# Row sums moved behind the low parts, and exponents by chunk of keys in the last four steps

## The chip, the core and the metric

The kernel runs on one core of a Trainium2 chip. The time is device microseconds of one execution; the kernel before was run three times, and its median is 1180.52 us (1179.24 to 1181.24). The engines in the text are PE (TensorE: matmuls and transposes; PEld are its weight loads), DVE (VectorE), ACT (ScalarE), POOL (GpSimd) and SP (SyncE, which issues most of the DMAs).

## What is computed

One layer of a Perceiver: 8 batches of 64 latent tokens (512 wide) attend to 1601 context tokens each (384 wide) with 16 heads of 32, then a mixture of eight experts follows. The self-attention between them has a value part of no width (`HD - ROPE` is 0), so it adds nothing. The change lies in the softmax of the cross-attention.

```python
def _L0_xattn_ref(query, key, value, Wq, bq, Wk, bk, Wv, bv, Wo, bo):
    q = (query @ Wq + bq).reshape(B, Nq, 16, 32).transpose(0, 2, 1, 3)
    k = (key @ Wk + bk).reshape(B, Nk, 16, 32).transpose(0, 2, 1, 3)
    v = (value @ Wv + bv).reshape(B, Nk, 16, 32).transpose(0, 2, 1, 3)
    attn = jnp.einsum('bhqd,bhkd->bhqk', q, k) * SCALE
    attn = jax.nn.softmax(attn, axis=-1)
    out = jnp.einsum('bhqk,bhkd->bhqd', attn, v)
    return out.transpose(0, 2, 1, 3).reshape(B, Nq, 512) @ Wo + bo

x = x + _L0_xattn_ref(_layernorm(x), ctx_768, ctx_768, ...)
x = x + _L0_attn_ref(_layernorm(x), ...)        # adds zero
x = x + _L0_ffn_ref(_layernorm(x), ...)         # router, top 2 of 8 experts
```

## The kernel before

**Stages.** A first stage (to about 68 us) normalises the tokens, makes the queries and projects keys and values of batch 0. Then come 8 batches of 8 steps. A step handles two heads of one batch: 2 x 64 queries fill the 128 partitions, and the 1601 keys stand in four chunks of 384, 384, 384 and 449 columns, one PSUM bank each. The first seven rounds are a hardware loop whose body is steps 1 to 7 of batch b and step 0 of batch b+1; the last batch's steps 1 to 7 stand behind it, written out. Then come the output projection, the router and the loop over the experts' blocks (to the end).

**High and low parts.** Most fp32 operands are used as two parts, a rounded high part, cast by ACT, and the rest, a subtraction on DVE. So every PSUM result that is used again is read twice, first by ACT, then by DVE. `pt_mix` holds both parts of the turned exponents, `k_mix` and `v_mix` those of the projected keys and values.

**One step, in its engines' order.** Each engine runs its own list, in order; semaphores tie the lists together.

- PE: scores of the four chunks, high and low query part (L1464, L1465); the context product of the step before (L1426, 13 matmuls); three units of a projection job for the next half batch (two of keys, one of values; L417 to L419); 13 transposes of the exponents (L1483) into the banks that held the scores; the job's two or three other units, of values. In step 0 it also spreads the reciprocal sums of the batch before (L1438).
- DVE: the maximum of each chunk (`mx`, L1082) and of the four (`negmax`, L1085); the context of the step before out of PSUM (`pv_high`, `pv_low`, `ot_raw`); low parts of the first three units (`k_mix` L987, `v_mix` L994); the sum of the two partial row sums (`total`, L1094); the low parts of the turned exponents, chunk by chunk (`pt_mix`, L1098), with two reciprocals (`rinv_all`, L1106) behind chunk 0; in step 0 the normalising product of the batch before (L1048); low parts of the other units (`v_mix`).
- ACT: two exponents, one over the chunks 0 to 2 (1152 columns, L767) and one over chunk 3 (449, L770), each with its row sum in a column of `rowsum`; high parts of the first three units (`k_mix` L727, `v_mix` L732); high parts of the turned exponents (`pt_mix`, L778); high parts of the other units.

**The waits that matter here.** The scores of a chunk wait until the low part of the same bank has been taken in the step before (`pt_split`). The transposes wait for `exp_done` (the first of them for the first exponents, those of chunk 3 for the second), `total` waits for both exponents, the reciprocals for `total_ready`. The sums are used once a batch: behind the context of step 7 a matmul turns `rinv_all` (L1430, waiting on `diag_ready`).

**The last batch's steps 4 to 7** have no job. In steps 4 and 5, 12 matmuls whose result nobody reads (L1415) stand where the job's first units were, in steps 6 and 7 the output projection of a tile (12 matmuls of three passes); 5 more unread matmuls stand behind the transposes.

Exponents and sums as they stand on DVE before:

```python
dve.wait_ge(exp_done, 2 * n + 2)
nc.vector.tensor_reduce(total[:], rowsum[:], AX.X, ALU.add).then_inc(total_ready, 1)
for c in range(CHUNKS):
    dve.wait_ge(pt_high, CHUNKS * n + c + 1)
    ...
    if c == 0:
        dve.wait_ge(total_ready, n + 1)
        ...
```

Of the kernel before, what the change touches and what calls it, by code (L numbers as in the profile page):

```python
# [25 lines left out]
ALU = mybir.AluOpType  # L26
# [12 lines left out]
def bass_perceiver_layer_kernel(nc, x, ctx_t, wq, bq_t, wk, bk_t, wv, bv_t, wo, bo, router_w, router_b,  # L39
# [62 lines left out]
    with ExitStack() as stack:  # L102
# [27 lines left out]
        rowsum = sb("rowsum", [P, 2], F32)  # L130
# [266 lines left out]
        def rows_of(t):  # L397
            return P if t < KT - 1 else KLAST

# [303 lines left out]
        def _(act):  # L703
# [60 lines left out]
            def step(b, s, before, last=False):  # L764
                act.wait_ge(negmax_ready, STEPS * b + s + 1)
                w = KEY0[FULL]
                nc.scalar.activation(probs[:, 0:w].rearrange("p (c k) -> p c k", c=FULL),  # L767
                                     ps[:, SCORE_BANK:SCORE_BANK + FULL, 0:KEYS[0]], ACT.Exp,
                                     bias=negmax[:, 0:1], accum_out=rowsum[:, 0:1]).then_inc(exp_done, 1)
                nc.scalar.activation(probs[:, w:NK], ps[:, SCORE_BANK + FULL, 0:KEYS[FULL]], ACT.Exp,  # L770
                                     bias=negmax[:, 0:1], accum_out=rowsum[:, 1:2]).then_inc(exp_done, 1)
# [154 lines left out]
        def _(dve):  # L926
# [151 lines left out]
            def softmax(b, s, before, last=False):  # L1078
# [14 lines left out]
                dve.wait_ge(exp_done, 2 * n + 2)  # L1093
                nc.vector.tensor_reduce(total[:], rowsum[:], AX.X, ALU.add).then_inc(total_ready, 1)  # L1094
                for c in range(CHUNKS):
                    dve.wait_ge(pt_high, CHUNKS * n + c + 1)
                    m = CHUNK_TILES[c]
                    nc.vector.tensor_tensor(pt_mix[:, TILE0[c]:TILE0[c] + m, 1, :],  # L1098
                                            ps[:, SCORE_BANK + c, 0:m * P].rearrange("p (t r) -> p t r", t=m),
                                            pt_mix[:, TILE0[c]:TILE0[c] + m, 0, :].bitcast(F32),  # L1100
                                            ALU.subtract).then_inc(pt_split, 1)
                    if c == 0:
                        dve.wait_ge(total_ready, n + 1)
                        for h in range(2):
                            rows = slice(h * HALF, (h + 1) * HALF)
                            part = nc.vector.reciprocal(rinv_all[rows, h, s:s + 1], total[rows, :])  # L1106
                        part.then_inc(diag_ready, 1)
# [251 lines left out]
        def _(pe):  # L1359
# [94 lines left out]
            def step(b, s, before, last_batch=False):  # L1454
# [22 lines left out]
                for c in range(CHUNKS):  # L1477
                    if c == 0 or c == FULL:
                        pe.wait_ge(exp_done, 2 * n + (1 if c == 0 else 2))
# [212 lines left out]
```

## Time and profile before

| | |
|---|---|
| median of 3 runs | 1180.52 us (1179.24 to 1181.24) |
| the profiled execution | 1178.61 us, its span 1176.8 us |
| mean granted TensorE clock | 0.993 |
| busy PE, PEld, DVE, ACT, POOL | 1134.3, 1081.3, 980.9, 728.4, 499.8 us |
| one batch in the loop | 92.4 us |
| the last batch's steps 4 to 7 | about 8.4 us each |

Times in rows of the timeline are microseconds from the start of the span. A row gives start, duration, engine, line, operation, output and inputs, shapes and count; a bracket at its end says how long the engine sat idle before it and what ended that. A row with x3 or x4 merges so many neighbours. PEld rows show best when PE may go on, as a matmul's end is modelled.

### The profile page before, as it was taken

Reading aid. Unit: us, or ns where it says so; the run is one execution under the profiler, and the core shown is the slowest. Engines: PE = TensorE matmul, PEld = TensorE weight load, DVE = VectorE, ACT = ScalarE, POOL = GpSimd, SP = SyncE. Lnnn points to the kernel's source line nnn. Section 1 sums busy time; section 2 is a strip of 40 time slices with the busy share of each in tenths; the row PEclk is TensorE's granted clock in tenths of the full one; section 3 lists DMA queues with packets and bytes.
Section 4 is the critical chain, followed back from the end, with each engine's and each line's share of the span. In section 5 each row is a group of like instructions: output and inputs, shape, how many; then the busy total and the mean of one; then the engine's idle time right before and its main releaser. Section 6 shows DMA issues by size and latency. Waiting matters only on the chain.

```text
span 1176.8 us, 25102 instructions
## 1 busy us (share of the span) xinstructions
PE 1134.3 (96%) x8110; PEld 1081.3 (92%) x8110; DVE 980.9 (83%) x2286; ACT 728.4 (62%) x1505; POOL 499.8 (42%) x440
## 2 busy tenths in 40 slices
PE   4899999999999999999999999998999999999996
PEld 3799999999999999999999999986999999999996
DVE  6568888888889888888888888877888888888886
ACT  3455656656565656566565656654677777777774
POOL 6356555646546564655565564351112011111111
PEclk9899999999999999999999999999999999999999
DMA  5231212122121212121212211034787887878874
GB/s 185 82 92 42 64 54 60 57 59 60 43 72 40 64 49 64 47 65 46 62 40 72 64 40 44 27 130 144 215 270 234 267 247 235 234 244 270 239 234 117
DMA packets 82062, 137.49 MB, mean 117 GB/s; under 512 B 11513, under 2 KB 36217, under 8 KB 82033
## 3 DMA queue, kind: packets, MB, share of 16 engines
q1 hardware_dynamic: 78496, 129.12, 34.7%
q0 software_dynamic: 3536, 8.00, 3.4%
q8 instruction: 16, 0.26, 0.1%
q14 instruction: 14, 0.11, 0.0%
HBM read 129.96 MB, written 7.14 MB: 117 GB/s over the span
## 4 chain that ended last, share of the span: by engine, by line
PE 89%; DVE 5%; ACT 3%; issue 1%; DMA 1%; DVEq 1%; POOL 0%; ACTq 0%; SPq 0%; POOLq 0%
PE ps L1580 16%; PE ps L417 13%; PE ps L419 12%; PE ps L418 12%; PE ps L1426 8%; PE ps L1483 8%; PE ps L1581 6%; PE ps L1464 5%; PE ps L1465 4%; PE ps L1573 1%; PE ps L1415 1%; ACT y_gated L890 1%; PE ps L1616 1%; DMA wq_raw<-in_wq_dram 1%; DVE k_mix L987 1%
## 5 line engine op out<-in xcount | busy, mean ns | idle before, releaser
L555 POOL TENSOR_TENSOR ctx_hi<-ctx_raw,no_query 128x1152 fp32r<-128x1152 f32 x64 | 142.9, 2233 | 297.1 <-PE ps L419 287.5
L987 DVE SCALAR_TENSOR_TENSOR k_mix<-ps,bk_sb,k_mix 64x384 fp32r<-64x384 f32 (+1 forms) x256 | 162.2, 634 | 84.4 <-ACT k_mix L727 80.5
L767 ACT ACTIVATE probs<-ps,negmax 128x1152 f32<-128x1152 f32 x64 | 78.4, 1225 | 203.9 <-DVE negmax L1085 203.9
L417 PE MATMUL ps<-wv_hi,ctx_hi 128*128 128x256 f32 (+1 forms) x624 | 181.7, 291 | 6.7 <-DVE k_mix L987 6.5
L559 POOL TENSOR_TENSOR ctx_lo<-ctx_raw,ctx_hi 128x1152 fp32r<-128x1152 f32 x64 | 179.8, 2810 | 5.0
L419 PE MATMUL ps<-wv_hi,ctx_lo 128*128 128x256 f32 (+1 forms) x624 | 175.7, 282 | 0.0
L418 PE MATMUL ps<-wv_lo,ctx_hi 128*128 128x256 f32 (+1 forms) x624 | 175.2, 281 | 0.0
L727 ACT ACTIVATE k_mix<-ps,bk_sb 64x384 fp32r<-64x384 f32 (+1 forms) x256 | 150.9, 590 | 22.7 <-PE ps L419 18.0
L1580 PE MATMUL ps<-xg_mix,w_hi 128*128 128x320 f32 x584 | 163.3, 347 | 1.1 <-DVE h_sum L1262 1.1
L1580 PE MATMUL ps<-h_mix,w_hi 128*128 128x320 f32 x576 | 161.3, 349 | 2.7 <-DVE h_mix L1268 1.9
L1098 DVE TENSOR_TENSOR pt_mix<-ps,pt_mix 128x384 fp32r<-128x384 f32 (+1 forms) x256 | 138.7, 583 | 7.0 <-ACT pt_mix L778 5.0
L1581 PE MATMUL ps<-xg_mix,w_lo 128*128 128x160 f32 x584 | 137.7, 236 | 0.0
L1581 PE MATMUL ps<-h_mix,w_lo 128*128 128x160 f32 x576 | 135.8, 236 | 0.0
L417 PE MATMUL ps<-ctx_hi,wk_hi 128*128 128x384 f32 (+1 forms) x384 | 133.2, 347 | 0.0
L419 PE MATMUL ps<-ctx_hi,wk_lo 128*128 128x384 f32 (+1 forms) x384 | 132.3, 345 | 0.0
L418 PE MATMUL ps<-ctx_lo,wk_hi 128*128 128x384 f32 (+1 forms) x384 | 131.8, 343 | 0.0
L732 ACT CAST v_mix<-ps 128x256 fp32r<-128x256 f32 (+1 forms) x208 | 77.4, 373 | 83.3 <-PE ps L419 81.7
L1082 DVE TENSOR_REDUCE mx<-ps 128x1 f32<-128x384 f32 (+1 forms) x256 | 128.4, 562 | 0.6 <-issue 0.2
L417 PEld LDWEIGHTS ps<-wv_hi,ctx_hi 128*128 128x128 f32 (+1 forms) x624 | 115.8, 186 | 9.1 <-DVE k_mix L987 8.1
L418 PEld LDWEIGHTS ps<-wv_lo,ctx_hi 128*128 128x128 f32 (+1 forms) x624 | 116.2, 186 | 0.3
L419 PEld LDWEIGHTS ps<-wv_hi,ctx_lo 128*128 128x128 f32 (+1 forms) x624 | 115.7, 185 | 0.0
L778 ACT CAST pt_mix<-ps 128x384 fp32r<-128x384 f32 (+1 forms) x256 | 111.5, 530 | 4.9 <-PE ps L1483 4.9
(217 smaller groups left out, 2714.4 us busy)
## 6 DMA issues: line engine op xcount, KB each, us to landing
w_raw<-in_w_dram SPq DMA_DIRECT2D x76, 1024.0 KB, 6.1
ctx_raw<-in_ctx_t_dram SPq DMA_DIRECT2D x48, 576.0 KB, 3.8
ctx_raw<-in_ctx_t_dram SPq DMA_DIRECT2D x16, 673.5 KB, 4.1
out_dram<-acc POOLq DMA_DIRECT2D x2, 1024.0 KB, 10.6
q_both<-q_scratch SPq DMA_DIRECT2D x14, 128.0 KB, 3.0
x<-in_x_dram SPq DMA_DIRECT2D x1, 1024.0 KB, 5.6
wq_raw<-in_wq_dram SPq DMA_DIRECT2D x1, 1024.0 KB, 8.1
q_scratch<-q_out SPq DMA_DIRECT2D x1, 1024.0 KB, 6.2
```

Source lines behind the costliest of these rows:

```text
L417: pe.matmul(acc_ap, a_hi, b_hi, start=start, stop=False)
L418: pe.matmul(acc_ap, a_hi, b_lo, start=False, stop=False)
L419: return pe.matmul(acc_ap, a_lo, b_hi, start=False, stop=stop)
L555: nc.gpsimd.tensor_tensor(ctx_hi[slot][:, :, 0:n], ctx_raw[slot][:, :, 0:n], no_query[:].rearrange("p (o i) -> p o i", o=1).broadcast_to([ ...
L559: nc.gpsimd.tensor_tensor(ctx_lo[slot][:, :, 0:n], ctx_raw[slot][:, :, 0:n], ctx_hi[slot][:, :, 0:n].bitcast(F32), ALU.subtract).then_inc( ...
L727: last = nc.scalar.activation(k_mix[rows, 2 * a + i, KEY0[c]:KEY0[c] + m], ps[rows, bank, 0:m], ACT.Identity, bias=bk_sb[rows, a:a + 1])
L778: nc.scalar.copy(pt_mix[:, TILE0[c]:TILE0[c] + n, 0, :], ps[:, SCORE_BANK + c, 0:n * P].rearrange("p (t r) -> p t r", t=n)).then_inc(pt_hi ...
L987: last = nc.vector.scalar_tensor_tensor(out=k_mix[other, 2 * a + i, cols], in0=ps[rows, bank, 0:m], scalar=bk_sb[rows, a:a + 1], in1=k_mix ...
L1082: part = nc.vector.tensor_reduce(mx[:, c:c + 1], ps[:, SCORE_BANK + c, 0:KEYS[c]], AX.X, ALU.max)
L1098: nc.vector.tensor_tensor(pt_mix[:, TILE0[c]:TILE0[c] + m, 1, :], ps[:, SCORE_BANK + c, 0:m * P].rearrange("p (t r) -> p t r", t=m), pt_mi ...
L1580: pe.matmul(both.rearrange("p (i s) -> p i s", i=2), hi, mix, start=first, stop=False)
L1581: return pe.matmul(high, lo, mix[:, 0, :], start=False, stop=end)
```

## The change

Three things are changed.

1. `total` and the two reciprocals stand behind the four subtractions of `pt_mix` in every step, ahead of the job's other units. `total` and the first reciprocal, which waits for it, are now neighbours.
2. In the last batch's steps 4 to 7 ACT makes four exponents, one for each chunk, with four columns of sums; `total` adds four columns there.
3. In those steps PE's transposes of each chunk wait for that chunk's exponents alone.

```diff
-        rowsum = sb("rowsum", [P, 2], F32)
+        rowsum = sb("rowsum", [P, CHUNKS], F32)
@@
+        def exps_done(b, s, c, by_chunk):
+
+            if by_chunk:
+                return 2 * (STEPS * b + CHUNKS) + CHUNKS * (s - CHUNKS) + c + 1
+            return 2 * (STEPS * b + s) + (1 if c < FULL else 2)
@@ scalar engine, step
                 act.wait_ge(negmax_ready, STEPS * b + s + 1)
-                w = KEY0[FULL]
-                nc.scalar.activation(probs[:, 0:w].rearrange("p (c k) -> p c k", c=FULL),
-                                     ps[:, SCORE_BANK:SCORE_BANK + FULL, 0:KEYS[0]], ACT.Exp,
-                                     bias=negmax[:, 0:1], accum_out=rowsum[:, 0:1]).then_inc(exp_done, 1)
-                nc.scalar.activation(probs[:, w:NK], ps[:, SCORE_BANK + FULL, 0:KEYS[FULL]], ACT.Exp,
-                                     bias=negmax[:, 0:1], accum_out=rowsum[:, 1:2]).then_inc(exp_done, 1)
+                if last and s >= CHUNKS:
+                    for c in range(CHUNKS):
+                        nc.scalar.activation(probs[:, KEY0[c]:KEY0[c] + KEYS[c]], ps[:, SCORE_BANK + c, 0:KEYS[c]], ACT.Exp,
+                                             bias=negmax[:, 0:1], accum_out=rowsum[:, c:c + 1]).then_inc(exp_done, 1)
+                else:
+                    ...
@@ vector engine, softmax
-                dve.wait_ge(exp_done, 2 * n + 2)
-                nc.vector.tensor_reduce(total[:], rowsum[:], AX.X, ALU.add).then_inc(total_ready, 1)
                 for c in range(CHUNKS):
                     dve.wait_ge(pt_high, CHUNKS * n + c + 1)
                     ...
-                    if c == 0:
-                        dve.wait_ge(total_ready, n + 1)
-                        for h in range(2):
-                            rows = slice(h * HALF, (h + 1) * HALF)
-                            part = nc.vector.reciprocal(rinv_all[rows, h, s:s + 1], total[rows, :])
-                        part.then_inc(diag_ready, 1)
+                by_chunk = last and s >= CHUNKS
+                dve.wait_ge(exp_done, exps_done(b, s, FULL, by_chunk))
+                nc.vector.tensor_reduce(total[:], rowsum[:, 0:CHUNKS if by_chunk else 2], AX.X, ALU.add).then_inc(total_ready, 1)
+                dve.wait_ge(total_ready, n + 1)
+                for h in range(2):
+                    rows = slice(h * HALF, (h + 1) * HALF)
+                    part = nc.vector.reciprocal(rinv_all[rows, h, s:s + 1], total[rows, :])
+                part.then_inc(diag_ready, 1)
                 if s == 0 and before is not None:
                     normalise(before[0])
@@ tensor engine, step
                 for c in range(CHUNKS):
-                    if c == 0 or c == FULL:
-                        pe.wait_ge(exp_done, 2 * n + (1 if c == 0 else 2))
+                    by_chunk = last_batch and s >= CHUNKS
+                    if by_chunk or c == 0 or c == FULL:
+                        pe.wait_ge(exp_done, exps_done(b, s, c, by_chunk))
```

On DVE, in a step of the loop, from the low part of the third unit to those of the last two. Before:

```order
L994 TENSOR_TENSOR v_mix<-ps,v_mix 128x4x64 [waits proj_high]
L1093 ISA
L1094 TENSOR_REDUCE total<-rowsum 128x1 [waits exp_done]
L1098 TENSOR_TENSOR pt_mix<-ps,pt_mix 128x3x128 [waits pt_high]
L1106 RECIPROCAL rinv_all<-total 64x1 [waits total_ready]
L1106 RECIPROCAL rinv_all<-total 64x1
L1098 TENSOR_TENSOR pt_mix<-ps,pt_mix 128x3x128 [waits pt_high] x2
L1098 TENSOR_TENSOR pt_mix<-ps,pt_mix 128x4x128 [waits pt_high]
L981 REGISTER_ALU
```

The same place now (the lines have moved by some numbers: L1098 is L1107, L1094 is L1113, L1106 is L1117, L994 is L1005):

```order
L1005 TENSOR_TENSOR v_mix<-ps,v_mix 128x4x64 [waits proj_high]
L1107 TENSOR_TENSOR pt_mix<-ps,pt_mix 128x3x128 [waits pt_high] x3
L1107 TENSOR_TENSOR pt_mix<-ps,pt_mix 128x4x128 [waits pt_high]
L1112 ISA
L1113 TENSOR_REDUCE total<-rowsum 128x1 [waits exp_done]
L1117 RECIPROCAL rinv_all<-total 64x1 [waits total_ready]
L1117 RECIPROCAL rinv_all<-total 64x1
L992 REGISTER_ALU
```

The four subtractions have moved up past `total` and the reciprocals, and the first reciprocal now follows the instruction that it waits for.

On ACT, in step 4 of the last batch, from the exponents to the cast of the output weights. Before:

```order
L767 ACTIVATE probs,rowsum<-ps,negmax 128x1152 [waits negmax_ready]
L770 ACTIVATE probs,rowsum<-ps,negmax 128x449
L778 CAST pt_mix<-ps 128x3x128 [waits pt_ready] x3
L778 CAST pt_mix<-ps 128x4x128 [waits pt_ready]
L788 CAST wo_hi<-wo_raw 128x2048 [waits wo_loaded]
```

The same place now (L767 and L770 are L774, L778 is L789, L788 is L799):

```order
L774 ACTIVATE probs,rowsum<-ps,negmax 128x384 [waits negmax_ready]
L774 ACTIVATE probs,rowsum<-ps,negmax 128x384 x2
L774 ACTIVATE probs,rowsum<-ps,negmax 128x449
L789 CAST pt_mix<-ps 128x3x128 [waits pt_ready] x3
L789 CAST pt_mix<-ps 128x4x128 [waits pt_ready]
L799 CAST wo_hi<-wo_raw 128x2048 [waits wo_loaded]
```

The exponents of chunks 0 to 2 are three instructions instead of one; nothing else on ACT moves.

## Rows read from the trace of the kernel before

**Rows 1.** The page: busy time by engine, and the chain that ended last.

```profile
PE 1134.3 (96%) x8110; PEld 1081.3 (92%) x8110; DVE 980.9 (83%) x2286; ACT 728.4 (62%) x1505; POOL 499.8 (42%) x440
...
PE 89%; DVE 5%; ACT 3%; issue 1%; DMA 1%; DVEq 1%; POOL 0%; ACTq 0%; SPq 0%; POOLq 0%
```

**Rows 2.** Waits, whole span: waiter, releaser, us in total, times, longest us.

```profile
PEld ps L1464 <- DVE pt_mix L1098: 17.6, 78, 0.5
...
DVE v_mix L994 <- ACT v_mix L732: 8.0, 14, 1.5
```

**Rows 3.** Timeline of DVE over one step in the loop, maxima to maxima.

```profile
402.31 2.00 DVE L1082 TENSOR_REDUCE mx<-ps 128x1 f32<-128x384 f32 x4
404.35 0.16 DVE L1085 TENSOR_REDUCE negmax<-mx 128x1 f32<-128x4 f32 x1
...
407.56 2.53 DVE L987 SCALAR_TENSOR_TENSOR k_mix<-ps,bk_sb,k_mix 64x384 fp32r<-64x384 f32 x4 [1.34 <-ACT k_mix L727]
410.12 0.42 DVE L994 TENSOR_TENSOR v_mix<-ps,v_mix 128x256 fp32r<-128x256 f32 x1
410.46 0.14 DVE L1094 TENSOR_REDUCE total<-rowsum 128x1 f32<-128x2 f32 x1
410.52 0.55 DVE L1098 TENSOR_TENSOR pt_mix<-ps,pt_mix 128x384 fp32r<-128x384 f32 x1
410.99 0.32 DVE L1106 RECIPROCAL rinv_all<-total 64x1 f32<-64x1 f32 x2
411.34 1.62 DVE L1098 TENSOR_TENSOR pt_mix<-ps,pt_mix 128x384 fp32r<-128x384 f32 x3
412.87 0.74 DVE L994 TENSOR_TENSOR v_mix<-ps,v_mix 128x256 fp32r<-128x256 f32 x2
413.54 2.00 DVE L1082 TENSOR_REDUCE mx<-ps 128x1 f32<-128x384 f32 x4
```

**Rows 4.** Timeline of the same step: ACT, and PE's transposes.

```profile
404.54 1.23 ACT L767 ACTIVATE probs<-ps,negmax 128x1152 f32<-128x1152 f32 x1 [3.19 <-DVE negmax L1085]
...
406.37 2.35 ACT L727 ACTIVATE k_mix<-ps,bk_sb 64x384 fp32r<-64x384 f32 x4
...
407.92 1.44 PEld L1483 LDWEIGHTS ps<-ident,probs 128*128 128x128 f32 x13
```

**Rows 5.** Timeline of PEld: first scores and context, a step with waits, one without.

```profile
411.44 0.19 PEld L1464 LDWEIGHTS ps<-k_mix,qbd_hi 128*128 128x128 f32 x1
...
413.33 1.64 PEld L1426 LDWEIGHTS ps<-pt_mix,v_mix 128*128 128x128 f32 x13
...
735.86 0.19 PEld L1464 LDWEIGHTS ps<-k_mix,qbd_hi 128*128 128x128 f32 x1
...
737.26 1.64 PEld L1426 LDWEIGHTS ps<-pt_mix,v_mix 128*128 128x128 f32 x13
```

**Rows 6.** Timeline of DVE over step 0 in the loop, maxima to maxima.

```profile
436.70 2.00 DVE L1082 TENSOR_REDUCE mx<-ps 128x1 f32<-128x384 f32 x4
...
447.63 0.41 DVE L1048 TENSOR_TENSOR ot_raw<-ot_raw,ps 128x256 f32 x1
...
448.60 0.42 DVE L994 TENSOR_TENSOR v_mix<-ps,v_mix 128x256 fp32r<-128x256 f32 x1 [0.22 <-ACT v_mix L732]
449.11 2.02 DVE L1082 TENSOR_REDUCE mx<-ps 128x1 f32<-128x384 f32 x4
```

**Rows 7.** Timeline of step 5 of the last batch: exponents on ACT, transposes on PEld.

```profile
771.04 1.22 ACT L767 ACTIVATE probs<-ps,negmax 128x1152 f32<-128x1152 f32 x1 [1.57 <-DVE negmax L1085]
...
772.77 0.20 ACT L770 ACTIVATION_READ_ACCUMULATOR probs<-ps,negmax 128x1 f32 x1
...
773.57 1.58 PEld L1483 LDWEIGHTS ps<-ident,probs 128*128 128x128 f32 x13
```

**Rows 8.** Timeline behind step 7 of the last batch: reciprocals on DVE, context on PEld.

```profile
792.08 0.32 DVE L1106 RECIPROCAL rinv_all<-total 64x1 f32<-64x1 f32 x2
792.43 1.62 DVE L1098 TENSOR_TENSOR pt_mix<-ps,pt_mix 128x384 fp32r<-128x384 f32 x3
...
794.12 1.55 PEld L1426 LDWEIGHTS ps<-pt_mix,v_mix 128*128 128x128 f32 x13 [1.24 <-issue]
```

More of the change, by code:

```diff
@@ L765, in step @@
                 act.wait_ge(negmax_ready, STEPS * b + s + 1)
-                w = KEY0[FULL]
-                nc.scalar.activation(probs[:, 0:w].rearrange("p (c k) -> p c k", c=FULL),
-                                     ps[:, SCORE_BANK:SCORE_BANK + FULL, 0:KEYS[0]], ACT.Exp,
-                                     bias=negmax[:, 0:1], accum_out=rowsum[:, 0:1]).then_inc(exp_done, 1)
-                nc.scalar.activation(probs[:, w:NK], ps[:, SCORE_BANK + FULL, 0:KEYS[FULL]], ACT.Exp,
-                                     bias=negmax[:, 0:1], accum_out=rowsum[:, 1:2]).then_inc(exp_done, 1)
+                if last and s >= CHUNKS:
[3 more added lines that the diff above has]
+                else:
+                    w = KEY0[FULL]
+                    nc.scalar.activation(probs[:, 0:w].rearrange("p (c k) -> p c k", c=FULL),
+                                         ps[:, SCORE_BANK:SCORE_BANK + FULL, 0:KEYS[0]], ACT.Exp,
+                                         bias=negmax[:, 0:1], accum_out=rowsum[:, 0:1]).then_inc(exp_done, 1)
+                    nc.scalar.activation(probs[:, w:NK], ps[:, SCORE_BANK + FULL, 0:KEYS[FULL]], ACT.Exp,
+                                         bias=negmax[:, 0:1], accum_out=rowsum[:, 1:2]).then_inc(exp_done, 1)
                 has_job = not (last and s >= CHUNKS)
```

## The prediction

> **What bounds the kernel now.** I read the page first: PE is busy for 96% of the span and 89% of the chain that ended last [rows 1]. Taken alone this says that PE sets the time, and that every wait of PE is time to be won. The table of waits then names one wait of PE that the change touches: in 78 places, 17.6 us in all, the scores of a chunk wait for a low part `pt_mix` [rows 2]. The third view, the timeline of one step, says who is really late there.
>
> Follow DVE through the step [rows 3]. The maxima start at 402.31, `negmax` at 404.35. ACT has then been idle for 3.19 us and starts the exponents at 404.54, and at 406.37 the high parts of the keys [rows 4]. DVE idles 1.34 us, but for ACT's `k_mix`, not for PE, and from 407.56 to the next maxima at 413.54 it runs without a gap: keys, values, `total`, low parts, reciprocals, low parts, values, maxima. So DVE and ACT close a ring, from maxima to maxima 413.54 - 402.31 = 11.23 us long, in which nothing waits for PE. PE on the other hand comes to its transposes at 407.92, some 1.5 us after the exponents ended at about 406.4 [rows 4]. In such a step PE's wait for `pt_mix` is a result: it is held to the pace of the ring.
>
> PE is the late one in a single place of a round, step 0, whose job, context and spreading are more work. There the last `v_mix` of DVE idles 0.22 us for ACT, which waits for PE [rows 6]; over the whole span this wait has only 14 entries [rows 2]. Step 0 lasts 449.11 - 436.70 = 12.41 us. DVE's ring would need 11.23, plus about 0.33 for the normalising product (start to start like a `v_mix`, two of which take 413.54 - 412.87 = 0.67), plus 0.17 at the end of the loop's body (448.60 + 0.34 = 448.94, but the maxima start at 449.11): 11.73. So 0.68 us of step 0 is PE's.
>
> **Part 1: sums behind the low parts, 64 steps.** What PE gains: `total` takes 410.52 - 410.46 = 0.06 us from start to start, the two reciprocals 411.34 - 410.99 = 0.35 [rows 3]. Both are gone from ahead of the last low part, which comes 0.41 us earlier. A step with waits spends 413.33 - 411.44 = 1.89 us from first scores to context, one without 737.26 - 735.86 = 1.40 [rows 5], so PE can use 0.41 of the 0.49 it loses; without waits it would be at the context at 412.84, and the low part lets it go at 413.33 - 0.41 = 412.92.
>
> What DVE pays: nothing is taken off its list, and the two neighbours now depend on each other. Before, four tenths of a microsecond of other work stood between `total` and the reciprocal, so `total` cost only its 0.06. Now the reciprocal waits for the whole of it: 0.14 us of duration and a gap, as between the maxima and `negmax`, which also waits for its neighbour (402.31 + 2.00 = 404.31 to 404.35: 0.04). 0.18 - 0.06 = 0.12 us more on the ring per step. No row shows this very pair. The bounds: 0.08 (no gap at all) and 0.16 (twice the gap). I take 0.12, as the `negmax` row is the nearest.
>
> By the Trainium skill (VectorE: DVE Perf Modes, "The DRAIN you can't avoid") a semaphore between chained operations costs nothing: eight copies took the same time with one after each and with one after the last. That speaks for a price of zero, and is weighed as a rival below. The row at 410.46 does not agree as it stands: `total`, which nobody waits for at once, occupies 0.06 of its 0.14 us.
>
> Behind the low parts stand the job's last values and then the maxima; both are later by 0.12 us. ACT's next exponents follow. PE has 1.5 us in hand at the transposes, so it does not feel this. The sums themselves are needed only behind step 7's context.
>
> Summed for a round of the loop: seven steps are the ring's. In step 0 two times compete. DVE's: without the 0.68, and with 0.12 for each of steps 6 (whose `total` is ahead of the maxima of 7), 7 and 0, it ends at -0.68 + 0.36 = -0.32 us. PE's: it comes out of step 6 0.41 earlier and keeps that, -0.41. The later one holds: -0.32. The other five steps add 5 x 0.12 = 0.60. A round is **0.28 us longer**; seven rounds make +2.0. The first step, outside of the loop, adds 0.1.
>
> The last batch: its first three steps go like those of the loop, and PE, late at step 4, enters it about 0.41 - 0.24 = 0.17 us earlier. In steps 4 to 7 PE sets the pace with its own list; the last low part may free some hundredths at the scores, an estimate of 0.2 us for the three steps. Behind step 7 nothing else stands ahead of the context than the last low parts: the reciprocals from 792.08 to 792.43 lie before them, and the context starts at 794.12, right behind 792.43 + 1.62 = 794.05 [rows 8]. `total` stood in an idle place here and gives nothing. So -0.35 us; the sums that now come behind are covered by the 1.55 us of the context's 13 matmuls, which stand ahead of the matmul that needs them. From there on a chain of PE, DVE and the loop over experts follows, so it all moves with it.
>
> **Part 2: exponents by chunk, four steps.** First exponents 771.04, second ones done at 772.77 + 0.20 = 772.97, transposes 773.57 [rows 7]: PE comes 0.60 us after the exponents are done, as 12 matmuls stand ahead on its list. So an earlier first chunk opens nothing. Two more exponents make ACT longer: at least their accumulator reads, 2 x 0.20 = 0.4 us if little else comes with them, at most 1.4 if each brought half a microsecond of its own. The cover for the fourth chunk is 0.60 plus nine or ten of the 13 transposes of 1.58 us in all, 1.1: 1.7 together. Cost 0 between both ends, gain 0. At the upper end ACT's high part of chunk 0, behind the exponents on its list, would be some 0.4 us later (1.4 less 0.60 and the 0.4 of chunk 0's own transposes), and the 0.35 us that the low parts gain from the moved reciprocals covers that.
>
> The Trainium skill (Perfetto Trace Analysis, "Optimizing Scalar/DVE Operations") says that breaking up instructions may let work be done sooner where ScalarE causes bubbles on another engine. By it the four steps would gain; the 0.60 us shows that there is no bubble to take out here.
>
> **The sum**: +2.0 + 0.1 - 0.17 - 0.2 - 0.35 = +1.4 us. The profiled execution took 1178.61 us (span 1176.8), 1.9 below the median of the runs shown; 1180.0 on its scale, **1181.9** on that of the median. The bounds of the price (0.08 and 0.16) move a round by 8 x 0.04 = 0.32 at most, seven rounds by 2.2: 1179.7 to 1184.1 is this case's own range.
>
> **Rivals.**
> 1. *The semaphore is free.* Price 0 for the pair. Then DVE's end of step 0 is -0.68, PE's -0.41; a round gains 0.41, seven 2.9. With -0.41 at step 4, -0.2 and -0.35 it is -3.9: 1176.6. For it: small independent operations do overlap. Against: `negmax` starts behind the whole of the maxima, not inside of it.
> 2. *PE is the bound after all* [rows 1], and its waits are the price. Of 17.6 us [rows 2] 0.41 in each of 26 steps (78 / 3) is won, 10.7, and 0.8 in the last batch: 1169. Against it: the ring without a gap in rows 3.
> 3. *PE can't use its lead* (the slower side). Its units take one of three banks in turn, and a unit of values waits for the low part of the keys three units earlier, which DVE takes at 407.56 + 2.53 and 0.12 later with every step. If that wait takes the place of the one removed, PE comes into step 0 no earlier than before, on the ring's delayed clock: all 8 steps cost 0.12, 7 x 0.96 = 6.7, and -0.35 + 0.1 leaves +6.4: 1186.9. It decides where the wait eats more than 0.4 us. For it: no row shows the slack there. Against: a step with waits had PE held at the scores, not at these units.
> 4. *The change does not do what it says* for the exponents: that is part of my forecast, with nothing in the time.
>
> **How the numbers follow.** My case 0.53, rival 1 0.18, rival 2 0.12, rival 3 0.17. About 0.2%, 2.4 us, is what a measurement of this kernel can tell from no change: 1178.2 to 1182.9 is "same". Of my case's range some 0.14 lies above this, 0.39 within. Faster: 0.18 + 0.12 = 0.30; same 0.39; slower 0.14 + 0.17 = 0.31. As both signs hold much, my case's own range is given above; the range for 8 in 10 reaches to rivals 1 and 3 and leaves out rival 2 and some of the tails: 1176.0 to 1187.5.
>
> **What would show it.** In the changed profile `total` should start about 0.59 us behind the start of the last low part (1.53 us of the three in rows 3 less 2 x 0.47), and the reciprocal 0.18 behind `total`; maxima to maxima should be 11.35 us in the ring's steps and about 11.8 in step 0. PE's waits for `pt_mix` should be a few us instead of 17.6, with no gain to match: PE would idle for other things, or lie further ahead at the transposes. The transposes of the last batch's steps 4 to 7 should start right behind the 12 matmuls as before. If the steps of 11.23 become shorter, my ring is wrong; if step 0 stays at 12.4, rival 3 is right; if the reciprocal starts within 0.1 of `total`, rival 1.

## The result: 0.26% longer

| | runs | median, us | lowest to highest, us |
|---|---|---|---|
| before, on the same chip | 20 | 1179.14 | 1178.22 to 1181.28 |
| after | 20 | 1182.92 | 1181.14 to 1184.20 |

The ratio is 1.0026, with an interval of 1.0020 to 1.0033: about 3.1 us longer, where the forecast had 1.4. (The two medians alone lie 3.8 us, 0.32%, apart.) The time lies in the range; the sign is right, and the size just crosses the 0.2% that the forecast called no change. The profiled execution of after took 1182.73 us, with a span of 1181.0.

The profile after. First the page's busy time and chain, to be held against [rows 1]:

```profile
PE 1139.5 (96%) x8110; PEld 1087.9 (92%) x8110; DVE 976.0 (83%) x2286; ACT 726.4 (62%) x1521; POOL 499.1 (42%) x440
...
PE 89%; DVE 4%; ACT 3%; issue 1%; DMA 1%; DVEq 0%; POOL 0%; ACTq 0%; SPq 0%; POOLq 0%
```

ACT has 16 instructions more: two exponents and their two accumulator reads in four steps. Nothing else on these lines says where 3 us went; PE is still "the bound" to a reader of this page. The waits (us in total, times, longest), against [rows 2]:

```profile
PEld ps L1475 <- DVE pt_mix L1107: 9.0, 31, 0.3
...
DVE v_mix L1005 <- ACT v_mix L738: 6.2, 6, 1.5
```

Both waits of [rows 2] became shorter, 17.6 to 9.0 and 8.0 to 6.2, and yet the kernel is slower. The reason stands in the timeline of DVE over one step of the loop, against [rows 3] (start, length, instruction):

```profile
405.17 2.01 DVE L1093 TENSOR_REDUCE mx<-ps 128x1 f32<-128x384 f32 x4
407.21 0.16 DVE L1096 TENSOR_REDUCE negmax<-mx 128x1 f32<-128x4 f32 x1
...
410.42 2.53 DVE L998 SCALAR_TENSOR_TENSOR k_mix<-ps,bk_sb,k_mix 64x384 fp32r<-64x384 f32 x4 [1.31 <-ACT k_mix L733]
412.98 0.42 DVE L1005 TENSOR_TENSOR v_mix<-ps,v_mix 128x256 fp32r<-128x256 f32 x1
413.32 2.08 DVE L1107 TENSOR_TENSOR pt_mix<-ps,pt_mix 128x384 fp32r<-128x384 f32 x4
415.31 0.15 DVE L1113 TENSOR_REDUCE total<-rowsum 128x1 f32<-128x2 f32 x1
415.49 0.33 DVE L1117 RECIPROCAL rinv_all<-total 64x1 f32<-64x1 f32 x2
415.85 0.76 DVE L1005 TENSOR_TENSOR v_mix<-ps,v_mix 128x256 fp32r<-128x256 f32 x2
416.52 2.01 DVE L1093 TENSOR_REDUCE mx<-ps 128x1 f32<-128x384 f32 x4
```

From the keys on DVE has no pause, as before. From `total` to the reciprocal pass 415.49 - 415.31 = 0.18 us, where `total` was 0.06 ahead of its successor in [rows 3]. From maxima to maxima the step is 416.52 - 405.17 = 11.35 us. All lengths of steps below are from one `negmax` to the next; so measured, a step like this one takes 11.35 us in place of 11.22. Step 0, against [rows 6]:

```profile
439.94 2.01 DVE L1093 TENSOR_REDUCE mx<-ps 128x1 f32<-128x384 f32 x4
...
450.62 0.42 DVE L1059 TENSOR_TENSOR ot_raw<-ot_raw,ps 128x256 f32 x1
450.96 0.75 DVE L1005 TENSOR_TENSOR v_mix<-ps,v_mix 128x256 fp32r<-128x256 f32 x2
451.77 1.02 DVE L1093 TENSOR_REDUCE mx<-ps 128x1 f32<-128x384 f32 x2
```

The 0.22 us of idling before the last values are gone, and the step takes 451.77 - 439.94 = 11.83 us in place of 12.41.

The whole difference between the two profiled spans, 1181.0 - 1176.8 = 4.2 us, by stretches (`negmax` of the steps, and two groups of matmuls behind them):

| stretch | before, us | after, us | difference |
|---|---|---|---|
| start to the first step's `negmax` | 70.16 | 71.41 | +1.25 |
| to the second step's | 11.28 | 11.41 | +0.13 |
| to that of step 7 of the last batch | 706.18 | 708.24 | +2.06 |
| to the 32 matmuls `ps<-sel,xn` | 34.78 | 34.31 | -0.47 |
| those, and on to `ps<-who,sel` | 9.10 | 10.19 | +1.09 |
| to the end of the span | 345.30 | 345.44 | +0.14 |

The first row is not the change's: the instructions there are the same, and over the thirteen profiled executions of this study the first `negmax` came anywhere from 69.80 to 72.47 us. It goes with how long the kernel's first matmuls lasted (the last section has the rows). The next three rows are what the forecast is about. The fifth is new: `ps<-sel,xn`, the first matmuls of the part with the experts. Before, then after, around them:

```profile
822.40 6.29 PE L1624 MATMUL ps<-sel,xn 128*128 128x160 f32 x32 [1.55 <-DVE sel L1224]
```

```profile
825.37 7.39 PE L1636 MATMUL ps<-sel,xn 128*128 128x160 f32 x32 [1.56 <-DVE sel L1235]
```

They are the same 32 matmuls after the same idle time. The granted clock differs. Stretches of before, then of after (busy time of PE, PEld, DVE, ACT and POOL, then PEclk; the short stretch in each lies around the fall of the clock):

```profile
821.00:822.50 1.50, 0.10 (x1) 0.10 (x1) 1.43 (x7) 1.45 (x3) 0.00 (x0) 1.00 0.00 0
822.50:823.00 0.50, 0.50 (x4) 0.50 (x5) 0.50 (x1) 0.50 (x1) 0.00 (x0) 0.82 0.00 0
822.50:826.00 3.50, 3.50 (x15) 3.50 (x16) 3.10 (x12) 1.63 (x2) 0.00 (x0) 0.55 0.00 0
826.00:829.50 3.50, 3.50 (x24) 3.32 (x23) 2.62 (x12) 1.20 (x3) 0.00 (x0) 0.97 0.00 0
```

```profile
822.00:824.00 2.00, 1.80 (x17) 1.46 (x16) 1.50 (x11) 0.10 (x1) 0.00 (x0) 1.00 0.04 8
824.00:824.50 0.50, 0.00 (x0) 0.00 (x0) 0.43 (x3) 0.48 (x2) 0.00 (x0) 0.74 0.00 0
824.00:831.00 7.00, 5.63 (x21) 5.63 (x22) 6.32 (x27) 3.04 (x4) 0.00 (x0) 0.52 0.00 0
831.00:832.50 1.50, 1.50 (x14) 1.50 (x12) 0.49 (x1) 0.42 (x1) 0.00 (x0) 0.98 0.00 0
```

PE ran at about half of its clock (1.2 in place of 2.4 GHz) for some 3.5 us before, and for some 7 us after. Before, the clock fell 0.4 us behind the start of the 32 matmuls (0.82 in 0.5 us means half the clock from 822.82 on); after, it fell 1.1 us ahead of them, in the idle time (0.74: from 824.24 on). The 32 matmuls last 7.39 - 6.29 = 1.10 us longer, and that is the fifth row.

### The profile page after: what moved, and what is told of

Same layout as the page of the kernel before. It is cut to its first block, busy times and chain, and to the rows that moved or that the text cites. A ratio compares the mean times of both kernels' runs of the same rounds, so it can differ in the third digit from the quotient of the medians.

```text
span 1181.0 us, 25118 instructions
## 1 busy us (share of the span) xinstructions
PE 1139.5 (96%) x8110; PEld 1087.9 (92%) x8110; DVE 976.0 (83%) x2286; ACT 726.4 (62%) x1521; POOL 499.1 (42%) x440
## 4 chain that ended last, share of the span: by engine, by line
PE 89%; DVE 4%; ACT 3%; issue 1%; DMA 1%; DVEq 0%; POOL 0%; ACTq 0%; SPq 0%; POOLq 0%
PE ps L1592 16%; PE ps L423 13%; PE ps L425 12%; PE ps L424 12%; PE ps L1437 8%; PE ps L1495 8%; PE ps L1593 6%; PE ps L1475 5%; PE ps L1476 4%; PE ps L1585 1%; PE ps L1426 1%; ACT y_gated L901 1%; PE ps L1628 1%; DMA wq_raw<-in_wq_dram 1%; PE ps L1636 1%
## 5 line engine op out<-in xcount | busy, mean ns | idle before, releaser
L778 ACT ACTIVATE probs<-ps,negmax 128x1152 f32<-128x1152 f32 x60 | 73.4, 1224 | 215.6 <-DVE negmax L1096 215.6
L423 PE MATMUL ps<-wv_hi,ctx_hi 128*128 128x256 f32 (+1 forms) x624 | 185.5, 297 | 6.7 <-DVE k_mix L998 6.5
L1107 DVE TENSOR_TENSOR pt_mix<-ps,pt_mix 128x384 fp32r<-128x384 f32 (+1 forms) x256 | 132.8, 582 | 6.2 <-ACT pt_mix L789 6.2
L423 PEld LDWEIGHTS ps<-wv_hi,ctx_hi 128*128 128x128 f32 (+1 forms) x624 | 115.6, 185 | 12.8 <-DVE k_mix L998 10.1
L738 ACT CAST v_mix<-ps 128x256 fp32r<-128x256 f32 (+1 forms) x208 | 79.9, 385 | 71.1 <-PE ps L425 69.6
L1592 PEld LDWEIGHTS ps<-h_mix,w_hi 128*128 128x128 f32 x576 | 108.0, 188 | 6.2 <-DVE h_mix L1279 3.4
```

The costliest lines, as they stand in the source:

```text
L423: pe.matmul(acc_ap, a_hi, b_hi, start=start, stop=False)
L1592: pe.matmul(both.rearrange("p (i s) -> p i s", i=2), hi, mix, start=first, stop=False)
```

## The experiments

One table first; the sections below say what each line tells apart. "Ring step" is a step of the loop that is neither 0 nor 3 nor 7. Steps 3 and 7, with wider keys (450 columns in place of 384) and one low part of values more on DVE, take 11.94 us before and 12.06 after, so they move with the ring steps. "Round trip" is the time from the second step's `negmax` to that of step 7 of the last batch. Ratios are against runs of the kernel before on the same chip.

| kernel | ring step | step 0 | round trip | `sel,xn` | median | ratio (interval) |
|---|---|---|---|---|---|---|
| before | 11.22 | 12.43 | 706.18 | 6.29 | 1179.14 | 1 |
| after | 11.35 | 11.85 | 708.24 | 7.39 | 1182.92 | 1.0026 (1.0020 to 1.0033) |
| e1_sums_only | 11.35 | 11.85 | 708.04 | 7.62 | 1181.43 | 1.0011 (1.0000 to 1.0021) |
| e2_chunks_only | 11.22 | 12.42 | 706.23 | 6.29 | 1178.78 | 0.9983 (0.9974 to 0.9992) |
| e3_sum_ahead | 11.22 | 12.07 | 703.23 | 6.29 | 1176.06 | 0.9965 (0.9954 to 0.9976) |
| e4_recip_idle | 10.86 to 10.95 | 12.42 | 693.11 | 6.29 | 1165.71 | 0.9874 (0.9855 to 0.9894) |
| e5_fewer_matmuls | 11.22 | 11.73 | 700.95 | 7.44 | 1175.89 | 0.9960 (0.9947 to 0.9972) |
| e6_copy_in_ring | 11.32 | 12.33 | 710.77 | 6.08 | 1184.76 | 1.0045 (1.0028 to 1.0062) |
| e7_copy_beside | 11.23 | 12.42 | 706.28 | 6.29 | 1180.55 | 1.0000 (0.9990 to 1.0009) |
| e8_fill_before_sel | 11.35 | 11.85 | 708.26 | 5.14 | 1180.34 | 1.0004 (0.9995 to 1.0014) |
| e9_before_filled | 11.22 | 12.43 | 706.40 | 4.51 | 1179.32 | 0.9993 (0.9983 to 1.0003) |
| e10_after_filled | 11.35 | 11.85 | 708.40 | 5.21 | 1181.97 | 1.0014 (1.0005 to 1.0022) |
| e11_recip_idle_filled | 10.86 to 10.95 | 12.42 | 693.28 | 4.51 | 1166.98 | 0.9892 (0.9877 to 0.9907) |

The medians of one and the same kernel before were 1179.14, 1180.16, 1180.10 and 1180.23 us in four groups of runs, and its runs spread over 3 to 5 us. Differences near 1 us are therefore read from the round trips, which repeat within some 0.2 us (706.18 to 706.40 in before, e7 and e9).

### Which half of the change costs: e1 and e2

e1 is the changed kernel without the exponents by chunk, e2 the one with them alone.

```diff
-                if last and s >= CHUNKS:
+                if False:
...
-                by_chunk = last and s >= CHUNKS
+                by_chunk = False
```

> The changed kernel with the two exponents of before in the last batch's steps 4 to 7: only the sums behind the low parts are left. The ring theory (DVE and ACT set seven steps of eight, the dependent pair of sum and reciprocal adds 0.13 us to each) expects the changed kernel's time: 1182.9 within 0.7, steps of 11.35 us in the loop and 11.85 for step 0, and the transposes of the last four steps right behind the 12 matmuls. The rival that the four exponents, longer by some 0.3 us, are what made the kernel slower expects 1181 or less.

```diff
+                dve.wait_ge(exp_done, exps_done(b, s, FULL, by_chunk))
+                nc.vector.tensor_reduce(total[:], rowsum[:, 0:CHUNKS if by_chunk else 2], AX.X, ALU.add).then_inc(total_ready, 1)
                 for c in range(CHUNKS):
...
+                    if c == 0:
+                        dve.wait_ge(total_ready, n + 1)
+                        for h in range(2):
+                            rows = slice(h * HALF, (h + 1) * HALF)
+                            part = nc.vector.reciprocal(rinv_all[rows, h, s:s + 1], total[rows, :])
+                        part.then_inc(diag_ready, 1)
```

> The changed kernel with the sums back in their old places: only the exponents by chunk are left. The ring theory expects the time of the kernel before within 0.7 us (1179.1 in its 20 runs), with steps of 11.22 us: the 12 matmuls hide all of it. The rule that breaking up instructions lets work be done sooner would give up to 0.6 us in each of four steps: 1176.7. If the longer exponents cost something, they do so here: over 1180.5.

The moved sums alone give the steps of after, 11.35 and 11.85, and 708.04 us of the round trip's 708.24. The chunks alone give the steps of before and its round trip (706.23 against 706.18). So the second half of the change does nothing in the loop and, within 0.2 us, nothing in the last batch. The times of both kernels lie lower than their traces tell. e1's median, 1181.43, is 1.5 us under the time that was expected for it, and just above its rival's 1181; e2's ratio is 0.17% under 1, clear of it, though no stretch of its trace is shorter by more than 0.04 us (its profiled execution took 1180.02 us, that of before 1178.61). The exponents by chunk don't explain this: by after against e1 they would cost time, by e2 against before they would save it. So the times of the two halves stay undecided, and what they do to the steps is read from the traces. Step 4 of the last batch of after, in which PE comes to its transposes soonest, shows why the chunks change nothing ([rows 7] are of step 5):

```profile
766.90 0.58 ACT L774 ACTIVATE probs<-ps,negmax 128x384 f32<-128x384 f32 x1 [2.73 <-DVE negmax L1096]
...
769.10 0.22 ACT L774 ACTIVATION_READ_ACCUMULATOR probs<-ps,negmax 128x1 f32 x1
```

```profile
768.55 1.58 PEld L1495 LDWEIGHTS ps<-ident,probs 128*128 128x128 f32 x13
```

The exponents now last 769.32 - 766.90 = 2.42 us, where [rows 7] have 1.93. PE comes 768.55 - 766.90 = 1.65 us behind their start; the first chunk was there after 0.58, and the 13 transposes take 1.58 us, as in [rows 7], without a wait for the fourth chunk among them.

### Is it the neighbour? e3 and e4

e3 takes the dependent pair apart: `total` goes back ahead of the low parts, the reciprocals stay behind them.

```diff
+                by_chunk = last and s >= CHUNKS
+                dve.wait_ge(exp_done, exps_done(b, s, FULL, by_chunk))
+                nc.vector.tensor_reduce(total[:], rowsum[:, 0:CHUNKS if by_chunk else 2], AX.X, ALU.add).then_inc(total_ready, 1)
                 for c in range(CHUNKS):
...
-                by_chunk = last and s >= CHUNKS
-                dve.wait_ge(exp_done, exps_done(b, s, FULL, by_chunk))
-                nc.vector.tensor_reduce(total[:], rowsum[:, 0:CHUNKS if by_chunk else 2], AX.X, ALU.add).then_inc(total_ready, 1)
                 dve.wait_ge(total_ready, n + 1)
```

> The changed kernel with the sum of the partial sums ahead of the low parts again and only the two reciprocals behind them, so that the pair is apart by four subtractions. If the 0.13 us per step come from the reciprocal's wait for its neighbour, the ring's steps are 11.22 us again, and PE keeps the 0.35 us that the reciprocals took: step 0 shrinks from 12.43 to about 12.08, seven rounds by 2.5 us, the end by 0.35: 1176.3, faster than the kernel before. If the 0.13 us have another cause (place of the reciprocals, PE's earlier matmuls beside DVE), the steps stay at 11.35 and the time at 1182.9. If PE were the bound, its waits for the low parts would be won in every step: 1171 or less.

```profile
411.13 0.15 DVE L1106 TENSOR_REDUCE total<-rowsum 128x1 f32<-128x2 f32 x1
411.19 2.07 DVE L1110 TENSOR_TENSOR pt_mix<-ps,pt_mix 128x384 fp32r<-128x384 f32 x4
413.18 0.32 DVE L1117 RECIPROCAL rinv_all<-total 64x1 f32<-64x1 f32 x2
```

In DVE's timeline of e3 `total` is 0.06 us from start to start again, and the steps are 11.22. Nothing was added and nothing taken off; two dependent neighbours were parted. The round trip is 708.24 - 703.23 = 5.0 us shorter than after's, the time 0.6% less (the 32 matmuls `ps<-sel,xn` take 6.29 us here, 1.1 less than in after, which no row lays to the edit). The reciprocals stand where they stand in after, and PE keeps all but 0.06 us of its lead, so neither makes the 0.13 us. No run has the pair as neighbours without the semaphore, so whether the semaphore or the wait for the result costs it is not told apart. Step 0 keeps most of its gain, 12.07 against 12.43, because the low parts are still done earlier.

e4 goes on: the reciprocals of a step are made in the next one, behind the taking of the context, where DVE waits for ACT's keys; those of step 7 stay where they were. `total` has two columns for that, in turn.

```diff
+            def invert(b, s):
+                dve.wait_ge(total_ready, STEPS * b + s + 1)
+                for h in range(2):
+                    rows = slice(h * HALF, (h + 1) * HALF)
+                    part = nc.vector.reciprocal(rinv_all[rows, h, s:s + 1], total[rows, s % 2:s % 2 + 1])
+                part.then_inc(diag_ready, 1)
...
+                    if before[1] != STEPS - 1:
+                        invert(*before)
```

> As the run before it, but the reciprocals of a step are made in the next step, behind the context's parts, where DVE idles 1.3 us for ACT (those of step 7 stay behind the low parts, as the batch's end needs them; the sum has two columns, taken in turn). The ring theory expects the ring to shrink by the reciprocals' 0.35 us, to 10.87, until PE's own list is longer: that is 92.4 us less 11 waits of 0.16, about 90.6 us for a round. Seven rounds 12 us shorter, with the rest 1167. If DVE's list did not set the pace, taking work off it between the low parts and the maxima would leave the time of the run before it.

```profile
411.04 1.75 DVE L1047 TENSOR_TENSOR ot_raw<-pv_high,pv_low 32x64 f32 x2
412.80 0.33 DVE L1093 RECIPROCAL rinv_all<-total 64x1 f32<-64x1 f32 x2
413.18 2.53 DVE L998 SCALAR_TENSOR_TENSOR k_mix<-ps,bk_sb,k_mix 64x384 fp32r<-64x384 f32 x4
```

This step becomes 10.86, the 0.36 us less that the reciprocals took in the ring. Steps 1, 5 and 6 gain that much; steps 2 and 4 come to 10.92 and 10.95, step 3 to 11.87, while step 7, which keeps its own reciprocals, stays at 11.94 and step 0 at 12.42. A round takes 90.66 us, the 90.6 at which the expectation saw PE's own list take over; PE's waits for `pt_mix` are down to 0.8 us in all. The reciprocals here stand in DVE's old idle time; the wait for `k_mix` has no entry left in this step. The kernel takes 1165.71 us, 1.26% less than before: the largest gain of the study, from moving the same instructions to another place than the change did.

### Is the ring the bound, or PE? e5, e6, e7

Three edits of the kernel before, which take work from PE or give work to DVE.

```diff
-            pe.matmul(acc_ap, a_hi, b_lo, start=False, stop=False)
+            if b_lo is not None:
+                pe.matmul(acc_ap, a_hi, b_lo, start=False, stop=False)
...
-                                          wv_hi[:, k, cols], wv_lo[:, k, cols], k == 0, k == KC - 1)
+                                          wv_hi[:, k, cols], None if short else wv_lo[:, k, cols], k == 0, k == KC - 1)
```

> The kernel before, with less work for TensorE: in every step of the loop and of the last batch the last projection unit runs two of its three products (the one with the low part of the weights is left out, three matmuls), so those columns of the projection lack a correction; nothing else changes. Theory (the ring of VectorE and ScalarE sets seven of eight steps, TensorE is late in step 0 alone): the steps of 11.22 us stay, the step 0 of 12.43 us becomes some 12.1, one round 0.35 us shorter, the time about 1177.5 us (-2.5 with the last batch's steps). Rival (TensorE is the bound in every step): each of 59 steps is 0.3 to 0.35 us shorter, the time about 1160.

With 0.35 us less for PE in each step, the ring steps stay at 11.22: the rival's 20 us do not come. Step 0 gains, 12.43 to 11.73, twice what I expected, and the round trip is 5.2 us shorter. 11.73 is just the sum that the prediction gave for DVE's own needs in step 0. I read this as PE being late there by 0.70 us: it brings its lead from the steps ahead, and once the lead is large enough DVE holds this step too.

```diff
+        spare = sb("spare", [P, NQ], F32)
...
+                nc.vector.tensor_copy(spare[:], fold[:])
                 dve.wait_ge(exp_done, 2 * n + 2)
```

> The kernel before, with one more VectorE instruction, a copy of 128x64 fp32 that nobody reads, put ahead of the total in every step, where the change before us put its wait. Theory (the ring sets the step): each step of 11.22 us becomes longer by what the copy takes from start to start, 0.08 to 0.2 us, the step 0 of 12.43 stays or grows less, and the time is some 5 to 10 us longer (1185 to 1190). Rival (TensorE is the bound): the steps stay at 11.22, the time within 1 us of before.

> The same unread copy of 128x64 fp32, put behind the taking of the context instead, where VectorE of the kernel before stands idle and waits for ScalarE. Theory: the steps stay at 11.22 us and the time within 1 us of before. If any VectorE instruction costs its own length wherever it stands, the time is as long as with the copy in the ring.

e7 has the same copy right behind the taking of the context. DVE in e6 and then in e7, each in one step of the loop:

```profile
412.92 0.18 DVE L1094 COPY spare<-fold 128x64 f32<-128x64 f32 x1
413.02 0.15 DVE L1096 TENSOR_REDUCE total<-rowsum 128x1 f32<-128x2 f32 x1
```

```profile
407.97 0.30 DVE L1089 COPY spare<-fold 128x64 f32<-128x64 f32 x1
409.30 2.53 DVE L988 SCALAR_TENSOR_TENSOR k_mix<-ps,bk_sb,k_mix 64x384 fp32r<-64x384 f32 x4 [1.03 <-ACT k_mix L728]
```

In the ring the copy costs its 0.10 us from start to start in every ring step, and the time grows by 0.45% (1184.76 us, just under the expected 1185 to 1190), though PE has nothing more to do. Behind the context it takes 0.30 us, the wait for `k_mix` shrinks by as much (1.34 in [rows 3], 1.03 here), and the time is the same. What a DVE instruction costs here is a matter of its place, and the ring sets the step. In e6 step 0 got shorter by 0.10 (12.33). That fits a PE that is late there by its own list: it gets the time back that the steps ahead lost.

### The clock at `sel,xn`: e8, e9, e10, e11

`unread(8, ...)` sends eight matmuls of 128x512 into a bank that nobody reads.

```diff
+            unread(8, 2, wo_hi[:, 0, 0:P], wo_hi[:, 0, :])
             pe.wait_ge(sel_ready, 1)
```

e8 and e10 are the changed kernel with this line, e9 the kernel before with it, e11 is e4 with it.

> The changed kernel, with eight more matmuls that nobody reads put ahead of the wait for sel, where TensorE stands idle before the 32 matmuls ps<-sel,xn. If the lower granted clock of those 32 (7.39 us in the changed kernel's profile, 6.29 in the kernel before's) is a part of the difference that the steps don't explain: they take 6.3 us or less, and the time is some 1 us shorter than the changed kernel's (about 1181.8, against 1182.9). If not, they take 7.4 us or the time stays at 1182.9.

> The kernel before, with the same eight unread matmuls ahead of the wait for sel. If the changed kernel's steps and last batch cost it 1.6 us (2.06 from the first step to the last batch's step 7, less 0.47 up to the 32 matmuls ps<-sel,xn) and the rest of its loss is the longer stretch of half clock at those matmuls, the low stretch here is about as long as in the changed kernel with the matmuls filled in, and this kernel is 1.3 to 1.9 us faster than that one, near 1179. If the rest of the loss lies elsewhere, the difference stays at 2.8 to 3.1 us.

> The changed kernel with the eight unread matmuls once more, beside the kernel before with them, for the difference of the two: 1.3 to 1.9 us if the clock at ps<-sel,xn is the rest of the loss, 2.8 to 3.1 if not. By the run that was made: 1180.3.

> The kernel with the reciprocals in VectorE's idle place (1165.7), with the eight unread matmuls too. Its 32 matmuls ps<-sel,xn already had the short stretch of half clock (6.29 us), so the fill is worth 0 to 0.7 us: 1165 to 1165.7. If the fill is worth as much here as it was in the changed kernel, 1163.2.

The granted clock around the 32 matmuls in e9, then in e10:

```profile
821.00:823.00 2.00, 2.00 (x12) 1.64 (x11) 1.93 (x7) 1.95 (x3) 0.00 (x0) 1.00 0.00 0
823.00:827.00 4.00, 4.00 (x31) 4.00 (x30) 3.50 (x17) 1.07 (x2) 0.00 (x0) 1.00 0.00 0
```

```profile
823.00:825.00 2.00, 2.00 (x20) 1.93 (x20) 1.49 (x10) 0.00 (x0) 0.00 (x0) 1.00 0.03 8
825.00:829.00 4.00, 4.00 (x15) 3.38 (x14) 3.70 (x14) 3.15 (x4) 0.00 (x0) 0.58 0.00 0
829.00:832.00 3.00, 3.00 (x24) 3.00 (x23) 2.62 (x15) 0.00 (x0) 0.00 (x0) 0.99 0.00 0
```

In e9 the fill keeps the full clock. In e8 the 32 matmuls take 5.14 us, under the 6.3 that were expected, and the median of 1180.34 lies under the expected 1181.8 too. In e10, as in e8, the clock falls to half for some 3.5 us although PE had no idle time behind the router's small matmuls. The fall lies inside the fill there, so the eight matmuls last 3.05 us in e10 and 3.11 in e8, against 2.10 in e9, and the 32 matmuls start about 1.1 us later than in after. From step 7's `negmax` to `ps<-who,sel` the changed kernel takes 44.50 us, with the fill 43.40 (e8) and 43.36 (e10); before takes 43.88, with the fill 43.72. So the traces show a loss of about 1.1 us there, net of the fill's own time, that the fill takes out of the changed kernel. Without it, e10's stretch is 0.36 us shorter than e9's, near the 0.47 of the table of stretches, and with the round trips (708.40 against 706.40) the changed kernel is 2.00 - 0.36 = 1.64 us longer, inside the 1.3 to 1.9 expected.

The medians do not settle it. e9 and e10 differ by 2.65 us (ratios 0.9993 and 1.0014, each uncertain by some 0.001), nearer to the other expectation, and e8 and e10, the same kernel on two chips, by 1.6 us. What scatters most is the start: the first `negmax` came at 69.80 in the profiled execution of e9, at 72.47 in that of e10. For e11 the expectation held within scatter: no gain, 1166.98 against 1165.71, so the fill is not worth having there.

## Why the prediction was right in its steps and too low in its sum

- **The range says little.** 1176.0 to 1187.5 holds faster kernels and slower ones, and rivals 1 and 3 with them; that the time lies in it is no proof. What bears the mechanism out is the lengths of the steps.
- **The ring sets seven of eight steps.** Shown: 11.35 us as forecast, by e6 and e7 (place decides, not length) and e5 (less PE work leaves ring steps as they are). Steps 3 and 7 are longer by 0.71 us, which the prediction doesn't mention; they too became 0.13 us longer.
- **The price of the neighbours, 0.12 us.** Right: the gap from `total` to the reciprocal is 0.18, a ring step is 0.13 longer, and in e3, where the two are parted, the 0.13 is gone. Rival 1, a price of nothing, is out: the pair costs 0.12 us more than the parted one (e3's rows against after's). The Trainium skill (VectorE: DVE Perf Modes, "The DRAIN you can't avoid") says that a semaphore after each of eight chained copies took no longer than one after the last. That compares chains with and without semaphores, which no run here does, so it is neither confirmed nor contradicted.
- **Step 0, forecast about 11.8.** It is 11.83 to 11.85; rival 3 wanted 12.4. The wait that rival 3 names did come: the first product of a unit waits for `k_mix` 20 times in place of 7 over the whole span, but for 10.1 us in place of 8.1, so the 13 new waits are some 0.15 us long, under the 0.4 that it needed. A round takes 92.72 us in place of 92.40, +0.32, where the forecast had +0.28.
- **The round trip.** Forecast 2.0 for the seven rounds, -0.17 into step 4 and -0.2 behind it, 1.6 together; measured +2.25, +0.14 and -0.33, 2.06 together. The mis-sized term is the entry into step 4: PE's lead gave back 0.10 there (12.21 to 12.11), where I had 0.41 against the 0.24 that DVE loses ahead of it. e3, with PE's lead and no loss on DVE, gives back as little (12.12); why is not shown. Steps 4 to 7 are shorter as said (7.92 to 7.71, 8.40 to 8.31, 8.37 to 8.33).
- **Behind step 7.** Forecast -0.35. From `negmax` to the context it was 6.50 (787.62 to 794.12, [rows 8]) and is 6.01. Before, then after:

```profile
787.62 0.16 DVE L1085 TENSOR_REDUCE negmax<-mx 128x1 f32<-128x4 f32 x1
```

```profile
791.06 0.16 DVE L1096 TENSOR_REDUCE negmax<-mx 128x1 f32<-128x4 f32 x1
...
796.91 0.15 DVE L1113 TENSOR_REDUCE total<-rowsum 128x1 f32<-128x4 f32 x1
797.10 0.33 DVE L1117 RECIPROCAL rinv_all<-total 64x1 f32<-64x1 f32 x2
```

```profile
797.07 1.55 PEld L1437 LDWEIGHTS ps<-pt_mix,v_mix 128*128 128x128 f32 x13 [0.95 <-issue]
```

  The context starts before the reciprocals do, against [rows 8], and they are covered by it: -0.49.
- **Part 2 worth nothing.** Right in the traces (e1, e2); the times leave it open.
- **PE's waits for `pt_mix` a few us.** They are 9.0, more than I said, and the ring steps show no gain from it, as said. PE is nearer to the bound now: it comes to the transposes 410.23 - 409.33 = 0.90 us behind the exponents, 1.5 before:

```profile
409.13 0.20 ACT L781 ACTIVATION_READ_ACCUMULATOR probs<-ps,negmax 128x1 f32 x1
...
410.23 1.44 PEld L1495 LDWEIGHTS ps<-ident,probs 128*128 128x128 f32 x13
```

- **The step that failed** is the last sentence on the tail, "From there on a chain of PE, DVE and the loop over experts follows, so it all moves with it." It did not all move with it: at `ps<-sel,xn` PE's clock stayed at half for twice as long, +1.09 us, a term that the sum doesn't have. With it the trace gives 0.13 + 2.06 - 0.47 + 1.09 + 0.14 = 2.95 us without the start, and the runs 3.1. That they agree so well is partly luck: e1, with the stretches of after, came out only 1.3 us above before.

  Which length the low stretch has goes with where the clock fell. In after, e5 and e1 it fell 1.1, 1.0 and 0.65 us ahead of the 32 matmuls and stayed low for some 7 us. In e6 it fell 0.4 us ahead of them, in before, e2, e3, e4 and e7 0.4 to 0.6 us behind their start, and in all six it stayed low for some 3.5. e5 has the sums in their old places, so moved sums are not needed for the long stretch. What decides where the clock falls, and so whether the 1.09 us belong to the change, stays open.

  That most runs of the changed kernel have the long stretch is argued, not shown. The profiled executions with 7.39 to 7.62 us for these matmuls have a mean granted clock of 0.991, those with 6.08 to 6.29 have 0.993; 14 of the changed kernel's 20 runs read 0.991, and of 70 runs of the kernel before, beside the experiments, none did. In e1, six runs at 0.991 took 1182.49 us in the mean, four at 0.993 1180.06. But the one run of the changed kernel at 0.993 was its slowest, 1184.20 us, and the mean clock also counts half clock at the end of the span, where no matmul runs (the last 8.5 us of after, the last 5.7 of before).

## What to carry over

When one engine is busy 96% of the time and another has a row of instructions without a gap from one of its waits to the next, measure the length of that row against the step: in the steps that the row sets, a wait of the busy engine that is shortened without shortening the row gives nothing back (the gains came in step 0 and in the last batch, where PE is late). Within such a row two short instructions of which the second waits for the first should not be neighbours (0.13 us a step here), and an instruction whose result is needed late belongs into the one place where the engine idles (up to 0.36 us a step, 1.26% of the time). A time difference of a few tenths of a per cent should be taken apart by stretches before it is given to the edit: here 1.1 us of the profiled difference arose in matmuls that the edit does not touch, and 1.25 us ahead of the first step.

## What the chip showed that was not expected

- The same 32 matmuls behind the same 1.55 us of idle time ran for 6.08 to 6.29 us or for 7.39 to 7.62, with the half clock lasting some 3.5 or 7 us; the clock also fell for some 3.5 us where PE had been kept busy with eight more matmuls (e8, e10), and did not fall at all in e9 and e11 (4.51 us).
- The same instructions from the start to the first `negmax` took 69.80 to 72.47 us, and this goes with the first matmuls behind `xt_lo`. Where none of them lasted 0.63 us or more (before, e6, e9) the first `negmax` came at 69.80 to 70.19 us; with six to eight of them (after, e2 to e5, e7, e8, e11) at 71.41 to 71.91; with nine (e1, e10) at 72.44 and 72.47. PEclk reads 1.00 over these matmuls in after, so that the clock is the reason is not shown. In before, then in after, later ones of the same shape taking 0.39:

```profile
19.41 0.47 PE L417 MATMUL ps<-xt_hi,wq_hi 128*128 128x512 f32 x1 [1.61 <-DVE xt_lo L964]
20.18 0.40 PE L417 MATMUL ps<-xt_hi,wq_hi 128*128 128x512 f32 x1
```

```profile
19.14 0.77 PE L423 MATMUL ps<-xt_hi,wq_hi 128*128 128x512 f32 x1 [1.49 <-DVE xt_lo L975]
20.56 0.63 PE L423 MATMUL ps<-xt_hi,wq_hi 128*128 128x512 f32 x1
...
23.36 0.39 PE L423 MATMUL ps<-xt_hi,wq_hi 128*128 128x512 f32 x1
```
